# The second score quad before the branch, and the release of ScalarE by TensorE's sequencer

## The edit

- The quad of the second tile is computed from the queries without a shift, as that of the first tile was, and its exps take the shift as a bias too (UNSHIFTED goes from 2 exps to 4).
- This quad is issued after the load of the flag and ahead of the branch.
- The load of the flag no longer gives bounds for the value, so no assertion is made of it.
- The dummy matmul behind the branch is gone; the quads raise the scores' semaphore themselves, and TensorE's sequencer raises a new semaphore (s_clear) behind the branch, on which ScalarE waits once.
- The two warm-up matmuls behind the branch are gone.
- With the flag set, both first tiles are scored again inside the branch.

```diff
-UNSHIFTED = len(first_runs(0))
+AHEAD = 2
+UNSHIFTED = FIRST_EXPS[AHEAD]
...
-WARM_UP = [12, 2, 1, 2]
+WARM_UP = [12, 2, 1]
...
             act.wait_ge(s_bias, 1)
+            act.wait_ge(s_clear, 1)
             for n, (first, banks, at, columns, scored) in enumerate(EXPS):
...
             pe.wait_ge(s_k0, 1)
-            score_quad(0, Q0)
+            score_quad(0, Q0).then_inc(s_S, 1)
...
             pe.wait_ge(s_flag, 1)
-            general = pe.value_load(flag[0:1, 0:1], min_val=0, max_val=1)
+            general = pe.value_load(flag[0:1, 0:1])
+
+            pe.wait_ge(s_k0, 2)
+            pe.wait_ge(s_xc[0], 1)
+            pe.wait_ge(s_xc[1], 1)
+            score_quad(1, Q0).then_inc(s_S, 1)
             with pe.If(general == 1):
                 maxima()
-                score_quad(0, Q0S)
-
-            nc.tensor.matmul(aux_ps[:, 0:P], warm[:, 0:P], warm[:, 0:P], start=True, stop=True).then_inc(s_S, 1)
-
-            pe.wait_ge(s_xc[0], 1)
-            pe.wait_ge(s_xc[1], 1)
-            warm_up(WARM_UP[3], rows_ps[0])
+                for jt in range(AHEAD):
+                    score_quad(jt, Q0S).then_inc(m_rescored, 1)
+                pe.wait_ge(m_rescored, AHEAD)
+            pe.sem_inc(s_clear, 1)
+
             pe.wait_ge(s_q0, 2)
-            for jt in range(TILES - 1):
-
-
-                if jt > 0:
-                    pe.wait_ge(s_E, FIRST_EXPS[jt] + 1)
+            for jt in range(AHEAD - 1, TILES - 1):
+
+                pe.wait_ge(s_E, FIRST_EXPS[jt] + 1)
                 if jt + 1 == OT:
                     pe.wait_ge(s_k0, 3)
                 score_quad(jt + 1, Q0S).then_inc(s_S, 1)
```

More of the change, by code:

```diff
@@ L315, in build @@
         m_made, m_read = sem("m_made"), sem("m_read")
+        s_clear, m_rescored = sem("s_tiles_ahead_may_be_read"), sem("m_tiles_ahead_scored_again")
         block = ctx.enter_context(nc.Block())
@@ L567, in maxima @@
                 pe.wait_ge(s_k0, 3)
-                pe.wait_ge(s_xc[1], 1)
+                pe.wait_ge(s_S, AHEAD)
                 for moved in s_moved:
```

## The computation

```python
def attention(inputs, rot, ent):                 # inputs (4, 1024, 128), 16 heads of 8
    q, k, v = x * rot, x * ent, x                # per head and channel
    s = einsum('bhid,bhjd->bhij', q, k) / sqrt(8)
    return einsum('bhij,bhjd->bhid', softmax(s), v)

def ffn(x, fast_b, w_fc, w_proj, u, v, gate):    # 128 -> 512 -> 128
    h = bitlinear(x, w_fc) + gate * (x @ v.T @ fast_b.T @ u.T)
    r = maximum(h, 0)
    return bitlinear(r * r, w_proj)

x = x + attention(layernorm(x), rot, ent)
x = x + ffn(layernorm(x), ...)
```

## Baseline

| | before |
|---|---|
| median of three executions | 87.39 us |
| span of the profiled execution, slowest core | 85.3 us (cores 84.6 to 85.3) |
| PE (TensorE) busy | 75.8 us, 89% |
| ACT (ScalarE) busy | 68.7 us, 81% |
| DVE (VectorE) busy | 39.7 us, 47% |
| mean granted TensorE clock | 0.995 to 1.000 |
| the 49 exps of line 480 without a bias | 57.4 us, idle before them 2.1 us |
| the first 2 exps, with the bias | 2.1 us, idle before them 3.2 us |

### One profiled run, no edit

The page is one execution under the profiler, slowest core; times in us unless marked ns, Lnnn a source line. Parts: engine busy times, 40 slices in busy tenths (PEclk is TensorE's granted clock), DMA queues, the critical chain, the costliest instruction groups (busy, mean ns, idle before and its releaser), DMA issues.

```text
span 85.3 us, 1891 instructions; the slowest of 8 cores (84.6 to 85.3 us)
## 1 busy us (share of the span) xinstructions
PE 75.8 (89%) x782; PEld 35.5 (42%) x782; DVE 39.7 (47%) x116; ACT 68.7 (81%) x67; POOL 19.8 (23%) x40
## 2 busy tenths in 40 slices
PE   2977768599999999999989799999999999999960
PEld 1324312223233343232443355554555556567950
DVE  4888999999910000031030269510315606629650
ACT  1968608999999999999998899999998997901620
POOL 5567030082899991000000000000000000000030
PEclk9999999999999999999999999999999999999999
DMA  0948200288896975000000000000000000000004
GB/s 2 210 70 163 76 0 12 27 96 171 137 146 151 141 179 79 0 0 0 4 8 0 0 0 0 8 0 0 0 8 0 0 0 0 8 0 0 0 0 123
DMA packets 3803, 3.87 MB, mean 45 GB/s; under 512 B 1472, under 2 KB 2896, under 8 KB 3792
## 3 DMA queue, kind: packets, MB, share of 16 engines
q1 hardware_dynamic: 3360, 3.39, 21.7%
q10 hardware_dynamic: 432, 0.33, 1.9%
HBM read 1.09 MB, written 0.26 MB: 16 GB/s over the span
## 4 chain that ended last, share of the span: by engine, by line
PE 73%; ACT 7%; DVE 7%; DMA 5%; issue 3%; POOL 2%; SPq 0%; DVEq 0%; ACTq 0%
PE psum L622 34%; PE psum L603 14%; PE psum L544 9%; ACT E L480 7%; PE psum L674 5%; DMA X<-in_x 5%; PE psum L677 3%; POOL rstd L414 2%; PE psum L638 2%; PE psum L663 1%; DVE o_sb L994 1%; PE psum L652 1%; PE psum L670 1%; DVE XT L880 1%; DVE XN L820 1%
## 5 line engine op out<-in xcount | busy, mean ns | idle before, releaser
L480 ACT ACTIVATE E<-psum 128x1536 f32<-128x1536 f32 (+3 forms) x49 | 57.4, 1269 | 2.1 <-PE psum L603 1.7
L622 PE MATMUL psum<-E,V 128*32 128x256 f32 (+1 forms) x440 | 34.0, 421 | 0.6 <-DVE o_sb L994 0.5
L622 PEld LDWEIGHTS psum<-E,V 128*32 128x32 f32 x440 | 11.2, 109 | 14.1 <-issue 6.1
L603 PE MATMUL psum<-QT,KT 32*128 32x256 f32 (+1 forms) x160 | 15.7, 360 | 0.1
L603 PEld LDWEIGHTS psum<-QT,KT 32*128 32x128 f32 x160 | 8.4, 182 | 14.6 <-ACT E L480 8.4
L450 POOL TENSOR_TENSOR y<-projected,X 128x256 f32<-128x256 f32 x1 | 0.7, 721 | 49.3 <-ACT projected L492 49.3
L544 PE MATMUL psum<-Q_with_shift,K 32*128 32x512 f32 x56 | 8.0, 640 | 1.5 <-ACT E L480 1.2
L503 PE MATMUL psum<-warm 128*128 128x512 bf16 x17 | 5.9, 493 | 1.5 <-DVE warm L790 1.5
L1022 DVE COPY uT<-psum 16x512 f32<-16x512 f32 x1 | 0.7, 679 | 13.9 <-PE psum L646 13.9
L480 ACT ACTIVATE E<-psum,shift_all 128x512 f32<-128x512 f32 (+1 forms) x2 | 2.1, 1112 | 3.2 <-PE psum L709 3.2
L544 PEld LDWEIGHTS psum<-Q_with_shift,K 32*128 32x128 f32 x56 | 2.2, 182 | 5.4 <-ACT E L480 4.9
(11 more groups left out here) (113 smaller groups left out, 77.9 us busy)
## 6 DMA issues: line engine op xcount, KB each, us to landing
KT<-KS SPq DMA_DIRECT2D x6, 256.0 KB, 4.8
QT<-QS SPq DMA_DIRECT2D x6, 128.0 KB, 4.9
X<-in_x SPq DMA_DIRECT2D x2, 128.0 KB, 3.4
X<-in_x ACTq DMA_DIRECT2D x2, 128.0 KB, 3.6
w_fc<-in_L_ffn_w_fc SPq DMA_DIRECT2D x1, 256.0 KB, 4.2
w_proj<-in_L_ffn_w_proj SPq DMA_DIRECT2D x1, 256.0 KB, 4.6
out<-y SPq DMA_DIRECT2D x1, 128.0 KB, 1.8
out<-y SPq DMA_DIRECT2D x1, 64.0 KB, 1.7
```

The lines of the kernel that those rows point to most:

```text
L480: nc.scalar.activation(E[:, at:at + banks, columns], scores[:, :, columns], ACT.Exp, bias=shift_all[:, 0:1] if n < UNSHIFTED else 0.0).the ...
L603: last = nc.tensor.matmul(bank(bank_of(s))[:, width * i:width * (i + 1)], KT[rows, g - 1, P * jt:P * (jt + 1)], QT[rows, g - 1, P * q[0]:P ...
L622: last = nc.tensor.matmul(o_bank[VW * h:VW * (h + 1), columns], V[:, jt, HG * g + h, :], E[:, at, width * i + of_unit.start:width * i + of ...
```

## Timing with the edit

Slower: a run takes 1.5% more time than it did.

The changed kernel takes 88.64 us (median of four executions, 88.32 to 88.83) against 87.36 us before. The ratio is 1.015, with a 95% interval of 1.0109 to 1.0191: the change makes the kernel slower by about 1.3 us.

A forecast was written before the change was run, and what follows sets the result against it. ScalarE was taken to bound the start of the exp stage. Without dummy and check, with the second quad's issue added, the first exp moves from 13.16 to about 12.85: 0.3 us less, 87.1 us, range 86.6 to 87.6.

The forecast's parts named there:

- The place of the bound: Start of the exp stage: ScalarE bounds it, with its first exp at 13.16 us, then busy 9.81 of 10 us.
- The release: At the branch: dummy (0.24 us) and check go, quad issue is added; first exp moves from 13.16 to about 12.85.
- The move of the start to the end one to one: From first exp to kernel end: ScalarE and TensorE feed each other, so the 0.3 us shift reaches the end in full.
- The clock: TensorE ahead of the third quad: 1.00 in the main forecast; if it fell, quads take 2.3 us instead of 1.14.
- The way to slower: TensorE idles from about 13.1 to 15.5 us, clock falls, about 89 us; slower by over 1% got 0.08.

## Looking back

### Why the prediction missed

The main cause of the outcome is TensorE's clock. The change takes two warm-up matmuls (0.59 us, of results that nobody uses) away and moves the second quad forward, which leaves TensorE without work for 2.37 us ahead of the third quad, where its longest idle piece was 1.20 us. On 13 of 24 cores (before: 1 of 216) the granted clock then is 0.50 for about 3.4 us, 1.2 instead of 2.4 GHz. On the profiled execution that stretched the way from the third quad's start to a later exp from 3.27 to 4.87 us, and cores that fell took 86.0 to 86.6 us where others took 84.5 to 85.6. The proof is the changed kernel with nothing but four warm-up matmuls added in that gap: no core of 64 fell, and it took 86.87 us, 0.9962 of the kernel before, where the change itself is at 1.015.

- **The place of the bound.** The forecast started from ScalarE's first exp as the bound of the exp stage. That it bounds the start of the stage was right. It is also why the loss is not hidden: at half the clock ScalarE of the slowest core waited 1.56 us in one piece for scores.
- **The release.** The forecast was that the dummy (the small matmul behind the branch that released ScalarE, 0.24 us) and the check of the flag go, that the quad's issue is added, and that the first exp comes about 0.3 us earlier. Flag start to first exp went from 1.78 to 1.89 us over the cores to 1.41 to 1.56 us, by the medians 0.33 us less: right in kind and in size. The parts (dummy, check) were not measured one by one. Whether the branch may run while the quad is still multiplying, which the forecast left open, was settled by putting the quad back behind the branch: the first exp then came 1.27 to 1.37 us after the flag's start, another 0.1 to 0.2 us earlier, so the 1.14 us long quad holds the sequencer for a part of its length only.
- **The move of the start to the end one to one.** The forecast was that an earlier first exp reaches the end in full, and it put no cost on the bias of two more exps. This failed in part even on cores that kept their clock. The exps of the second tile now take the shift as a bias. On a core that kept its clock the one of 128x512 took 690 ns where it had taken 598, and the one of 128x1536 took 1551 where it had taken 1462. The Trainium skill, page "ScalarE: Activation LUTs", section "What ACT_TABLE_LOAD costs", says that each operand given by a pointer adds about 93 ns; the trace agrees with 92 and 89. Besides, the third quad started 0.14 us behind the exp that releases it, not 0.04 us; why was not settled, but with the second quad (and its exps without a bias) put back behind the branch it was 0.04 again. Together the third quad starts 2.84 us behind the first exp instead of 2.66, on core 0 of each profile. So about 0.2 of the 0.33 us was given back. From the flag's start to the end, the four cores that kept their clock took 73.64 to 74.06 us, where the eight before had taken 73.77 to 74.10. With the clock held by the four warm-ups in the gap, the eight cores took 73.60 to 73.80 us, and the time was 0.27 us below that of the kernel before. That this is close to the forecast 0.3 is in part luck: the 0.2 us given back stood nowhere in the sum.
- **The clock.** This is the step that failed and that turned the forecast of 0.3 us faster into 1.3 us slower. The sum left TensorE's clock at 1.00 and so put the removal of the warm-ups and the longer idle stretch at nothing; measured, the low clock cost 1.48 us on the slowest core of the profile. The way to slower was described as it happened: TensorE idle from about 13.1 to 15.5 us, quads at half rate, about 89 us. It got a chance of 0.08, and the only rows given on the clock were windows at 1.00. They showed that the clock held with the warm-ups in place, not that it would hold without them. The kernel before without its two warm-ups, and nothing else changed, took 1.0255 of its time. Those matmuls stood in a stretch where TensorE has nothing else to do, and that was the row to weigh: taking them away gained nothing on the path, since the second quad was needed only 2 us later.
- **Which part of the change did it.** Both the removal and the move. With the two warm-ups back ahead of the quad, so that only the move was left, 11 of 32 cores still fell and the ratio was 1.0119. With the quad back behind the branch and the warm-ups still gone, 16 of 56 fell and it was 1.0088.

What stays open is the exact condition under which the clock falls. Between the first and the third quad the longest idle piece of TensorE was at most 1.20 us in the three measured kernels that kept their clock and at least 1.40 us in the five where cores fell, but those three all had warm-up matmuls beside the second quad, and no run varied the length of the idle piece alone. The sum of the idle time does not separate them: 2.04 us before, with 1 core of 216, and 1.76 us with two warm-ups in the gap, with 5 of 32.

### What to carry to other kernels

Before taking out matmuls that compute nothing, or gathering TensorE's work in front of a wait, find the idle stretch that it leaves and ask what keeps the clock up there; a gain of 0.33 us at the start was outweighed by about 1.5 us from the low clock on the slowest core. In a program on eight cores look at the clock of every core and at several executions: in the kernel with two warm-ups in the gap only 5 of 32 cores fell, yet each execution had one, and the slowest core sets the time. Where work is moved ahead to hide a latency, put filler into the hole that it leaves, off the path: four matmuls turned 1.015 into 0.9962. Two were not enough here (1.0094).

### What was not expected of the hardware

- The low clock came after TensorE was at work again on core 7 (third quad at 15.53 us; the window from 15 to 17 us has a clock of 0.84, so the clock was down from about 17 - 2 x 0.16/0.5 = 16.4 us), but ahead of the third quad on core 2 of the kernel before without warm-ups (0.93 in the window from 13 to 15 us, so down from about 15 - 2 x 0.07/0.5 = 14.7 us; quad at 15.32). Cores that run the same program with nearly the same times fell or did not fall. The low stretch was about 3.4 us on core 7 and 6.8 us on that core 2.
- Eight cores multiply a rare event: with the quad back behind the branch 16 of 56 cores fell, and every execution had at least one.
- The branch took longer than 0.1 us. The Trainium skill, page "Advanced Engine Details and Errata", section "Control Flow Timing", has about 108 ns for a compare-and-branch. The trace differs: with the quad behind the branch, TensorE's sequencer row of the branch reads 0.35 us on core 0, and the measurement decides what to reckon with here. The load of the flag from SBUF into a register reads 0.49 us in the chain of the changed kernel.
